# One degree count per piece: six one-hot blocks added on VectorE ahead of a narrow matmul, in a graph and attention layer on one Trainium2 core

## Chip, core and metric

The kernel runs on one NeuronCore of a Trainium2 chip. The metric is the device time of one execution in microseconds (us), as the median of several runs. The engines are called as the profile calls them: PE is TensorE, PEld its weight loads, DVE is VectorE, ACT is ScalarE, POOL is GpSimd, SP is SyncE, which issues plain DMAs.

## The reference, cut to what matters

A layer of 1250 rows of 512 features has three branches: a graph branch, an attention branch with an MLP, and a routed FFN. The change touches the graph branch alone. For each node it sums the rows of its neighbours over 20000 edges and divides by its degree, the number of edges that end in it:

```python
src, dst = edge_index[0], edge_index[1]        # dst is sorted ahead of the call
agg = jax.ops.segment_sum(x[src], dst, num_segments=num_nodes)
deg = jax.ops.segment_sum(jnp.ones_like(dst, dtype=x.dtype), dst, num_segments=num_nodes)
deg = jnp.maximum(deg, 1.0)
agg = agg / deg[:, None]
return x + alpha * (agg @ W.T + b)
...
x = x + gnn(xn) + mix(xn)          # mix: attention with exp features, projection, MLP
x = x + ffn(layernorm(x))          # a row's own weights, chosen by its first value
```

## The kernel before

**The graph branch.** The nodes stand in NT = 10 tiles of T = 125. The sorted edges stand in columns of 125. A *piece* is six such columns (`VISITS = 6`), and a tile of nodes takes three pieces here, so there are 30. Two halves of a buffer, h = 0 and 1, take turns: `ring` holds the gathered neighbour rows (each as a high and a low f16 part of 512), `oh` the six one-hot blocks of 125 edges by 125 nodes.

Four engines work on a piece. POOL copies six columns of indices and issues six indirect DMAs that gather the rows (`gather_piece`, L620 and L625). DVE makes the six one-hot blocks in one instruction (`mask_piece`, L1018), a comparison of each edge's target with the node numbers. PE (`sum_piece`) waits for the mask (`oh_ready`) and, for each of the six blocks, for that block's DMA; then it runs two wide matmuls of 512 columns (L1338), which add the neighbour rows to the sums in PSUM bank 7 (`AGG`), and one narrow matmul of one column (L1340), which adds the block's edges to the degrees in bank 4 (`DEG`). The last narrow matmul of a piece signals `used_half`; on it POOL and DVE wait before they fill that half anew. After three pieces ACT copies the sums out, PE transposes them (L1305), multiplies them with the graph weights (L1289, `gwT`), and DVE scales the result by the reciprocal degree (L1044 to L1052).

**The work around it.** The pieces are spread over the attention branch by a table written out by hand: `PIECE_AT` names for each of the 30 pieces a place, and every engine puts its part of the piece at that place in its own order. The places are `("v", 9)`, the last tile of the values; `("qk", p, j)`, right after the j-th of six products that make queries and keys of head pair p (L1297); and `("it", p, t)`, in the loop over the ten tiles of pair p. In a step of that loop PE makes the features of tile t (L1289, `kT` and `qT`), attends for the pair before (L1289, `kv`), sums the keys of tile t-1 (L1412), transposes the query features of t-1 (L1305), and then does its part of the piece. DVE in the same step takes two maxima (L1113), makes the mask of the piece, finishes attention rows of the pair before where it is their turn (L1075, L1078), and copies the transposed features out (L1085). In a `qk` place DVE first does the rest of the query or key block before (L1098), then the mask. Each engine works strictly in that order.

Of the kernel before, what the change touches and what calls it, by code (L numbers as in the profile page):

```python
# [15 lines left out]
F16 = mybir.dt.float16  # L16
# [3 lines left out]
ALU = mybir.AluOpType  # L20
ACT = mybir.ActivationFunctionType
AX = mybir.AxisListType.X
# [6 lines left out]
def up(n):  # L29

    return (n + 31) // 32 * 32
# [26 lines left out]
def build(nc, x, src, dst, alpha, gW, gb, Wqkv, bqkv, Pm, Wp, bp, W1, b1, W2, b2, g1, be1, g2, be2, FW, out):  # L58
    N, D = x.shape
    E = src.shape[0]  # L60
    T = 125
# [4 lines left out]
    VISITS, PIECES, HALVES = 6, 3, 2  # L66
# [45 lines left out]
    DEG, KV, ATT, AGG = 4, 5, 6, 7  # L112
# [85 lines left out]
    def at(name, shape, dtype, offset):  # L198
        return nc.alloc_sbuf_tensor_at(name, shape, dtype, offset=offset)

    def place(size):

        o = top[0]
        top[0] += up(size)
        return o
# [10 lines left out]
    o_x = place(HALVES * VISITS * 2 * D * 2)  # L216
    o_oh = place(HALVES * VISITS * T * 2)
    o_idx = place(HALVES * VISITS * 4)
    o_g = place(18400)
    o_kv = place(2 * 2 * FC * (DH + 1) * 4)  # L220
    QUART = C * D * 4
# [28 lines left out]
    ring = at("ring", [128, HALVES * VISITS, 2 * D], F16, o_x)  # L250
    oh = at("oh", [T, HALVES * VISITS, T], F16, o_oh)
    idx = at("idx", [128, HALVES * VISITS], I32, o_idx)

    attn = [at("attn01", [T, NT, 256], F32, o_a), at("attn23", [T, NT, 256], F32, o_h)]
    xn = at("x2", [T, NT, D], F32, o_h + ROWS // 2)
# [32 lines left out]
    def small(name, shape, dtype):  # L288
        size = 2 if dtype in (F16, BF16) else 4
        for n in shape[1:]:  # L290
            size *= n
        return at(name, shape, dtype, place(size))
# [4 lines left out]
    one16 = small("one16", [T, 2], F16)  # L297
# [76 lines left out]
    with ExitStack() as ctx:  # L374
        P = [ctx.enter_context(nc.psum_tensor(f"bank{i}", [128, 512], F32)) for i in range(8)]

        def sem(name):
            return ctx.enter_context(nc.semaphore(name))
# [16 lines left out]
        idx_set = sem("idx_set")  # L395
        pieces_asked = sem("pieces_asked")
        oh_ready = [sem(f"oh_ready{h}") for h in range(HALVES)]
        used_half = [sem(f"used_half{h}") for h in range(HALVES)]
        dve = sem("dve")
        pool = sem("pool")  # L400
# [477 lines left out]
        def _(ve):  # L878
# [130 lines left out]
            turn = [ve.alloc_register(f"dve_turn{h}") for h in range(HALVES)]  # L1009
# [3 lines left out]
            def mask_piece(u, h):  # L1013

                ve.reg_add(turn[h], turn[h], 1)
                tile_ = ve.snap(place_, min_val=0, max_val=ETP - VISITS)
                ve.wait_ge(used_half[h], turn[h])
                nc.vector.scalar_tensor_tensor(  # L1018
                    out=oh[:, h * VISITS:(h + 1) * VISITS, :],
                    in0=dcol[:, bass.ds(tile_, VISITS)].unsqueeze(2).to_broadcast([T, VISITS, T]), scalar=-float(u * T),  # L1020
                    in1=iota[:, 0:T].unsqueeze(1).to_broadcast([T, VISITS, T]), op0=ALU.add, op1=ALU.is_equal
                    ).then_inc(oh_ready[h], 1)
                ve.reg_add(place_, place_, VISITS)

            def masks(at_):

                for u, j in pieces_at(at_):
                    h = (PIECES * u + j) % HALVES
                    if j == 0:
                        ve.reg_load(place_, bounds[u:u + 1, 0:1])  # L1030
                    if j < PIECES - 1:
                        mask_piece(u, h)
                    else:
                        count = ve.value_load(bounds[u:u + 1, 1:2], min_val=1, max_val=STEPS)
                        with ve.Fori(0, count) as _i:
                            mask_piece(u, h)
# [68 lines left out]
            for p in range(PAIRS):  # L1105
                for t in range(NT):
                    for w, name in enumerate(("kf", "qf")):
                        g = 2 * (p * NT + t) + w
                        bank = filled(ve, (name, p, t))
                        if g >= 4:  # L1110
# [3 lines left out]
                                                in_=bank[0:T, :].rearrange("p (i f) -> p i f", i=2), op=ALU.max,  # L1114
                                                axis=AX, negate=True).then_inc(max_ready, 1)
# [101 lines left out]
            for j, edge in enumerate(BINS):  # L1217
                ins = nc.vector.tensor_scalar(cmp[:, j, :], hn[:, :, 0], edge, None, ALU.is_gt)
# [60 lines left out]
        def _(pe):  # L1279
# [7 lines left out]
            def product(out_, pairs):  # L1287
                for n, (a, b) in enumerate(pairs):
                    ins = nc.tensor.matmul(out_, a, b, start=(n == 0), stop=(n == len(pairs) - 1))  # L1289
                return ins  # L1290

            def split_product(out_, high_low, start=True, stop=True):

                n = 3 * len(high_low)
                for i, (ah, al, bh, bl) in enumerate(high_low):
                    for j, (a, b) in enumerate(((ah, bh), (ah, bl), (al, bh))):
                        ins = nc.tensor.matmul(out_, a, b, start=(start and i + j == 0),  # L1297
                                               stop=(stop and 3 * i + j == n - 1))
                return ins
# [23 lines left out]
            turn = [pe.alloc_register(f"pe_turn{h}") for h in range(HALVES)]  # L1323
# [6 lines left out]
            def sum_piece(u, h):  # L1330

                pe.reg_add(turn[h], turn[h], 1)
                pe.reg_add(landed[h], landed[h], 16)
                pe.wait_ge(oh_ready[h], turn[h])
                for b in range(h * VISITS, (h + 1) * VISITS):
                    pe.wait_ge(got[b], landed[h])
                    for k in range(2):
                        nc.tensor.matmul(P[AGG][0:T, :], oh[:, b, :], ring[0:T, b, k * D:(k + 1) * D], start=False,  # L1338
                                         stop=False, skip_group_check=True)
                    ins = nc.tensor.matmul(P[DEG][0:T, 0:1], oh[:, b, :], one16[:, 0:1], start=False, stop=False,  # L1340
                                           skip_group_check=True)
                ins.then_inc(used_half[h], 1)

            def zero_sum(key, width, first):
# [7 lines left out]
            def gnn(place_):  # L1352

                for u in products_at(place_):
                    evacuated(pe, ("aggT", u))
                    bank = begin(("gnn", u))
                    product(bank[0:T, :], [(aggT[:, c, :], gwT[:, c, :]) for c in range(C)]
                            ).then_inc(psum_filled, 1)
                for u in turns_at(place_):
                    evacuated(pe, ("agg", u))  # L1360
                    transposes(("aggT", u), [agg[:, c * 128:(c + 1) * 128] for c in range(C)], T, 128)
                for u, j in pieces_at(place_):
                    h = (PIECES * u + j) % HALVES
                    if j == 0:
                        zero_sum(("agg", u), D, True)
                        zero_sum(("deg", u), 1, True)
                    if j < PIECES - 1:
                        sum_piece(u, h)
                    else:
                        count = pe.value_load(bounds[u:u + 1, 1:2], min_val=1, max_val=STEPS)  # L1370
                        with pe.Fori(0, count) as _i:
                            sum_piece(u, h)
                        zero_sum(("agg", u), D, False)
                        zero_sum(("deg", u), 1, False)
# [62 lines left out]
            for p in range(PAIRS):  # L1437
                for t in range(NT + 1):
                    if t < NT:
# [3 lines left out]
                        for w, name in ((1, "kf"), (0, "qf")):  # L1443
                            bank = begin((name, p, t))
                            for i in range(2):
                                both = qkT[w][:, i, t * T:(t + 1) * T]
                                ins = product(bank[0:T, i * NF:(i + 1) * NF], [(both, pmh[:, :]), (both, pml[:, :])])
# [35 lines left out]
            for n in range(4):  # L1483
# [5 lines left out]
                if n >= 1:  # L1489
                    pe.wait_ge(w2_low, 4)  # L1490
                    for t in tiles(n - 1):
# [3 lines left out]
                        for m in range(MC):  # L1495
                            if t == GROUPS[n - 1][0]:
                                pe.wait_ge(g_split, MC * (n - 1) + m + 1)
                            w = slice(m * D, (m + 1) * D)
                            ins = split_product(bank[0:T, :], [(gh[:, m, r], gl[:, m, r], w2h[:, w], w2l[:, w])],
                                                False, m == MC - 1)  # L1500
                        ins.then_inc(psum_filled, 1)
                if n < 3:
                    cn = CH[n][1]
                    pe.wait_ge(w1_low, C)
                    for m in range(MC):
                        bank = begin(("up", n, m))
                        for c in range(C):
                            if m == 0:
                                pe.wait_ge(h2_split, C * n + c + 1)
                            w = slice(c * M + m * 128, c * M + (m + 1) * 128)  # L1510
                            ins = split_product(bank[:, 0:cn], [(w1h[:, w], w1l[:, w], h2h[:, c, 0:cn],
                                                                 h2l[:, c, 0:cn])], c == 0, c == C - 1)
# [6 lines left out]
            for t in range(NT):  # L1519
                ins = nc.tensor.matmul(bank[0:T, (t + 1) * NB:(NT + 1) * NB], onesb[:, 0:T],  # L1520
                                       boh[:, t:t + 1, :].to_broadcast([T, NT - t, NB]), start=False,
                                       stop=(t == NT - 1))
# [3 lines left out]
            for t in range(NT):  # L1526
                ins = nc.tensor.matmul(bank[:, 0:2 * SLOT_TILES], ohb[:, t, :],
                                       inv[:, t, :, :].rearrange("p w j -> p (w j)"), start=(t == 0),
                                       stop=(t == NT - 1))
# [48 lines left out]
```

## Time and profile before

| | |
|---|---|
| median of 3 runs | 676.2 us (676.11 to 677.06) |
| the profiled execution's own time | 673.89 us |
| its span, first to last instruction | 672.1 us |
| PE busy | 581.2 us, 86% |
| DVE busy | 307.2 us, 46% |
| POOL busy | 245.5 us, 37% |
| ACT busy | 204.3 us, 30% |
| mean granted TensorE clock | 0.945 of 2.4 GHz |

The profile shows one execution. Busy times are of instructions that do work; waits, registers and the issue of DMAs are not in them. Matmuls overlap in the records: two that follow each other start 0.21 to 0.23 us apart and yet are each some 0.4 us long, so spacing is read from starts. A number in square brackets behind an instruction is how long its engine sat idle before it, and for whom.

### The profile page before, as it was taken

The page shows a single profiled execution, that of the slowest core. Times are in us where ns is not written, and L with a number is a line of the kernel's source. Part 1 is how long each engine was busy: PE and PEld are TensorE (multiplying, and loading weights), DVE is VectorE, ACT ScalarE, POOL GpSimd, SP SyncE. Part 2 cuts the span into 40 slices and gives each one's busy share as a digit, 9 for nine tenths or more (in the row PEclk, how much of TensorE's full clock was granted, in tenths as well). Part 3 has the DMA queues.
Part 4 walks back from the last instruction along what each step waited for, and adds up shares of the span by engine and source line. Part 5 has one row for each costly group of instructions (what it writes and reads, how often), then busy time and mean ns, then how long its engine had stood idle before and what let it go on. Part 6 is the DMA issues. An engine that isn't in the chain of part 4 may idle for free. (4 is left out here: it accounts for less than half of the span.)

```text
span 672.1 us, 8887 instructions
## 1 busy us (share of the span) xinstructions
PE 581.2 (86%) x3220; PEld 452.5 (67%) x3220; DVE 307.2 (46%) x586; ACT 204.3 (30%) x382; POOL 245.5 (37%) x312
## 2 busy tenths in 40 slices
PE   2439989998899998999979989997999999917994
PEld 1428767776788866887759687776788888703442
DVE  5972445535354344553436362265682634250111
ACT  2950224432433332333223320146340241201110
POOL 3215164646465654465626350011000101024772
PEclk9959999999999998999979999698999999966998
DMA  8476064656465664565689630007200063664651
GB/s 230 175 227 176 18 170 140 167 147 172 132 175 158 177 173 117 144 180 153 167 223 325 209 95 15 1 1 222 58 0 1 0 205 105 236 228 154 194 184 62
DMA packets 35946, 96.04 MB, mean 143 GB/s; under 512 B 5166, under 2 KB 5406, under 8 KB 35778
## 3 DMA queue, kind: packets, MB, share of 16 engines
q0 software_dynamic: 17520, 56.58, 28.7%
q1 hardware_dynamic: 18383, 38.89, 18.9%
q8 instruction: 27, 0.44, 0.3%
q14 instruction: 16, 0.13, 0.1%
HBM read 82.64 MB, written 13.65 MB: 143 GB/s over the span
## 5 line engine op out<-in xcount | busy, mean ns | idle before, releaser
L625 POOL DMA_INDIRECT ring<-x_rows,idx x180 | 177.4, 985 | 69.6 <-issue 45.7
L1338 PE MATMUL bank<-ring,oh 125*125 125x512 f16 x360 | 97.0, 408 | 18.1 <-DVE oh L1018 17.6
L811 ACT ACTIVATE ering<-bank,nmax 125x256 f32<-125x256 f32 x160 | 62.6, 476 | 103.0 <-DVE nmax L1113 61.1
L1113 DVE TENSOR_REDUCE nmax<-bank 125x2 f32<-125x512 f32 x80 | 51.3, 684 | 56.7 <-PE bank L1289 56.6
L659 POOL TENSOR_SCALAR tmp<-mv 125x4 f32<-125x4 f32 (+1 forms) x6 | 1.5, 249 | 180.4 <-DVE mv L892 180.4
L1338 PEld LDWEIGHTS bank<-ring,oh 125*125 125x125 f16 x360 | 36.6, 142 | 36.4 <-DVE oh L1018 21.5
L1289 PE MATMUL bank<-fw,yT 128*128 x104 | 48.8, 616 | 0.8 <-issue 0.7
L620 POOL COPY idx<-icol 128x6 int32 x30 | 5.6, 188 | 118.7 <-PE bank L1340 96.7
L1289 PE MATMUL bank<-kv,eqT 128*125 128x65 f32 x320 | 42.4, 281 | 2.2 <-DVE attn L1078 2.2
L1289 PEld LDWEIGHTS bank<-kv,eqT 128*125 128x125 f32 x320 | 41.0, 201 | 3.3 <-DVE attn L1078 2.7
L1412 PE MATMUL bank<-v,ering 125*128 125x65 f32 x320 | 41.9, 274 | 0.7 <-ACT ering L811 0.7
L1412 PEld LDWEIGHTS bank<-v,ering 125*128 125x128 f32 x320 | 39.0, 192 | 1.1 <-issue 1.0
L1098 DVE SCALAR_TENSOR_TENSOR qT<-bank,prmc,qT 64x500 fp32r<-64x500 f32 (+1 forms) x24 | 15.6, 650 | 47.9 <-ACT qT L788 47.7
L1289 PE MATMUL bank<-gwT,aggT 128*125 128x512 f32 x80 | 36.4, 598 | 0.4 <-ACT aggT L720 0.4
L1085 DVE COPY eqT<-bank 128x500 f32<-128x500 f32 x40 | 27.0, 676 | 19.9 <-PE bank L1305 19.9
L1340 PEld LDWEIGHTS bank<-one,oh 125*125 125x125 f16 x180 | 25.4, 141 | 15.4 <-issue 1.9
L860 ACT ACTIVATE gf<-bank,prmc 128x500 f32<-128x500 f32 (+1 forms) x24 | 14.4, 609 | 70.4 <-PE bank L1297 70.4
L1297 PE MATMUL bank<-hTh,wqkh 128*128 128x500 f32 (+1 forms) x96 | 35.6, 371 | 0.0
L1297 PE MATMUL bank<-h2h,w1h 128*128 128x500 f32 (+1 forms) x96 | 33.9, 353 | 1.6 <-DVE h2l L1158 1.6
L1289 PEld LDWEIGHTS bank<-fw,yT 128*128 128x128 f32 x104 | 19.6, 198 | 21.7 <-issue 21.7
L1297 PE MATMUL bank<-hTl,wqkh 128*128 128x500 f32 (+1 forms) x96 | 33.9, 353 | 0.0
L1297 PE MATMUL bank<-hTh,wqkl 128*128 128x500 f32 (+1 forms) x96 | 33.8, 352 | 0.0
(223 smaller groups left out, 1224.0 us busy)
## 6 DMA issues: line engine op xcount, KB each, us to landing
fw<-in_L_ffn_W SPq DMA_DIRECT2D x3, 1024.0 KB, 7.8
fw<-in_L_ffn_W SPq DMA_DIRECT2D x1, 3072.0 KB, 13.7
ring<-x_rows,idx POOLq DMA_INDIRECT x180, 3.7
gst<-in_x SPq DMA_DIRECT2D x10, 224.0 KB
acc_kept<-gst SPq DMA_DIRECT2D x10, 224.0 KB
acc<-acc_kept SPq DMA_DIRECT2D x1, 2240.0 KB
wqk<-in_L_mix_Wqkv SPq DMA_DIRECT2D x1, 2048.0 KB, 10.0
w1s<-in_L_mix_W SPq DMA_DIRECT2D x1, 2048.0 KB, 25.3
```

The lines of the kernel that those rows point to most:

```text
L620: nc.gpsimd.tensor_copy(idx[:, h * VISITS:(h + 1) * VISITS], icol[:, bass.ds(tile_, VISITS)]).then_inc(idx_set, 1)
L625: gp.indirect_dma_start(out=ring[:, b, :].bitcast(F32), out_offset=None, in_=d_x16, in_offset=bass.IndirectOffsetOnAxis(ap=idx[:, b:b + 1] ...
L811: e = nc.scalar.activation(ering[:, 2 * (t % 2) + w, i * NF:(i + 1) * NF], bank[0:T, i * NF:(i + 1) * NF], ACT.Exp, bias=nmax[:, g % 4, i: ...
L860: read_out(nc.scalar.activation(gf[:, m, 0:cn], bank[:, 0:cn], ACT.Gelu, bias=b1c[:, m:m + 1]), ("up", n, m))
L1085: read_out(nc.vector.tensor_copy(eqT[:, :, t * T:(t + 1) * T], bank[:, 0:2 * FC * T].rearrange("p (f t) -> p f t", t=T)), ("qT", p, t))
L1098: ins = nc.vector.scalar_tensor_tensor(out=qkT[w][o, i, c0:c0 + cn], in0=bank[r, 0:cn], scalar=bqkc[r, w * C + p:w * C + p + 1], in1=qkT[w ...
L1113: nc.vector.tensor_reduce(out=nmax[:, g % 4, :], in_=bank[0:T, :].rearrange("p (i f) -> p i f", i=2), op=ALU.max, axis=AX, negate=True).th ...
L1289: ins = nc.tensor.matmul(out_, a, b, start=(n == 0), stop=(n == len(pairs) - 1))
L1297: ins = nc.tensor.matmul(out_, a, b, start=(start and i + j == 0), stop=(stop and 3 * i + j == n - 1))
L1338: nc.tensor.matmul(P[AGG][0:T, :], oh[:, b, :], ring[0:T, b, k * D:(k + 1) * D], start=False, stop=False, skip_group_check=True)
L1340: ins = nc.tensor.matmul(P[DEG][0:T, 0:1], oh[:, b, :], one16[:, 0:1], start=False, stop=False, skip_group_check=True)
L1412: ins = nc.tensor.matmul(P[bank_][:, a * (DH + 1):(a + 1) * (DH + 1)], ering[:, 2 * (t % 2), a * 128:(a + 1) * 128], v65[:, t, 2 * p + i, ...
```

## The change

VectorE gets a second instruction for each piece. After the mask it adds the six one-hot blocks, block by block, into one block of 125 edges by 125 nodes (`oh_sum`), whose entries are whole numbers up to six. It reads `oh` with the six blocks as the innermost dimension, so neighbouring reads lie T x 2 = 250 bytes apart. A new semaphore `oh_made` stands between the two, and `oh_ready`, for which PE waits, is signalled by the sum. PE runs one narrow matmul per piece, on `oh_sum`, after the six pairs of wide ones, in place of one behind each pair.

```diff
@@ build, buffers @@
+    o_sum = place(HALVES * T * 2)
...
+    oh_sum = at("oh_sum", [T, HALVES, T], F16, o_sum)
...
+        oh_made = [sem(f"oh_made{h}") for h in range(HALVES)]
@@ mask_piece, VectorE @@
                     out=oh[:, h * VISITS:(h + 1) * VISITS, :],
                     in0=dcol[:, bass.ds(tile_, VISITS)].unsqueeze(2).to_broadcast([T, VISITS, T]), scalar=-float(u * T),
                     in1=iota[:, 0:T].unsqueeze(1).to_broadcast([T, VISITS, T]), op0=ALU.add, op1=ALU.is_equal
-                    ).then_inc(oh_ready[h], 1)
+                    ).then_inc(oh_made[h], 1)
+                ve.wait_ge(oh_made[h], turn[h])
+                with nc.allow_low_precision("whole numbers up to six"):
+                    nc.vector.tensor_reduce(out=oh_sum[:, h, :],
+                                            in_=oh[:, h * VISITS:(h + 1) * VISITS, :].rearrange("p b t -> p t b"),
+                                            op=ALU.add, axis=AX).then_inc(oh_ready[h], 1)
                 ve.reg_add(place_, place_, VISITS)
@@ sum_piece, TensorE @@
                     for k in range(2):
                         nc.tensor.matmul(P[AGG][0:T, :], oh[:, b, :], ring[0:T, b, k * D:(k + 1) * D], start=False,
                                          stop=False, skip_group_check=True)
-                    ins = nc.tensor.matmul(P[DEG][0:T, 0:1], oh[:, b, :], one16[:, 0:1], start=False, stop=False,
-                                           skip_group_check=True)
+                ins = nc.tensor.matmul(P[DEG][0:T, 0:1], oh_sum[:, h, :], one16[:, 0:1], start=False, stop=False,
+                                       skip_group_check=True)
                 ins.then_inc(used_half[h], 1)
```

On DVE, in the attention loop of the first head pair around its second piece, `("it", 0, 4)`, this stands before the change (`nmax` are the maxima, `eqT` the copied features):

```order
L1113 TENSOR_REDUCE nmax<-bank 125x2 [waits bank_read2,psum_filled]
L1015 ISA
L1018 ISA [waits used_half0]
L1018 SCALAR_TENSOR_TENSOR oh<-dcol,iota 125x750
L1023 REGISTER_ALU
L1085 COPY eqT<-bank 128x4x125 [waits psum_filled]
```

And there now:

```order
L1121 TENSOR_REDUCE nmax<-bank 125x2 [waits bank_read2,psum_filled]
L1018 ISA
L1021 ISA [waits used_half0]
L1021 SCALAR_TENSOR_TENSOR oh<-dcol,iota 125x750
L1028 TENSOR_REDUCE oh_sum<-oh 125x125 [waits oh_made0]
L1031 REGISTER_ALU
L1093 COPY eqT<-bank 128x4x125 [waits psum_filled]
```

The new reduction stands between the mask and whatever DVE does next; nothing else on DVE has moved.

On PE, in the first piece of the program, at `("v", 9)`, this stands before, for the last two of its six blocks (`got` are the semaphores of the gathering DMAs):

```order
L1338 MATMUL bank<-ring,oh 125x512 [waits got4]
L1338 MATMUL bank<-ring,oh 125x512
L1340 MATMUL bank<-one_106,oh 125x1
L1338 MATMUL bank<-ring,oh 125x512 [waits got5]
L1338 MATMUL bank<-ring,oh 125x512
L1340 MATMUL bank<-one_106,oh 125x1
```

And there now:

```order
L1346 MATMUL bank<-ring,oh 125x512 [waits got4]
L1346 MATMUL bank<-ring,oh 125x512
L1346 MATMUL bank<-ring,oh 125x512 [waits got5]
L1346 MATMUL bank<-ring,oh 125x512
L1348 MATMUL bank<-one_107,oh_sum 125x1
```

Five narrow matmuls and their weight loads are gone from the piece, and the sixth reads the sum. The piece's first wide matmul waits for `oh_ready` as before, which is now the end of the sum.

## Rows read from the trace of the kernel before

**Rows 1.** The page's busy times of two engines: us, share, instructions

```profile
PE 581.2 (86%) x3220; PEld 452.5 (67%) x3220; DVE 307.2 (46%) x586; ACT 204.3 (30%) x382; POOL 245.5 (37%) x312
```

**Rows 2.** 76 to 408 us: length; PE, PEld, DVE, ACT, POOL busy; PEclk, DMA, GB/s

```profile
76.00:408.00 332.00, 311.60 (x2037) 248.51 (x2036) 156.95 (x264) 110.17 (x238) 173.15 (x207) 0.98 0.58 164
```

**Rows 3.** Waits on PE, 76 to 408 us: total, times, longest

```profile
PE bank L1338 <- DVE oh L1018: 17.6, 13, 3.2
```

**Rows 4.** Narrow matmuls by line: busy us, mean ns

```profile
L1340 PE MATMUL bank<-one,oh 125*125 125x1 f16 x180 | 30.5, 169 | 0.0
```

**Rows 5.** The second piece, DVE and PE in order of time: start, us

```profile
85.50 0.94 DVE L1018 SCALAR_TENSOR_TENSOR oh<-dcol,iota 125x750 f16<-125x750 f16 x1
...
86.49 0.65 PE L1338 MATMUL bank<-ring,oh 125*125 125x512 f16 x2 [1.27 <-DVE oh L1018]
...
86.98 0.17 PE L1340 MATMUL bank<-one,oh 125*125 125x1 f16 x1
...
87.00 0.62 PE L1338 MATMUL bank<-ring,oh 125*125 125x512 f16 x2
...
89.45 0.47 PE L1297 MATMUL bank<-hTh,wqkh 128*128 128x500 f32 x1
```

**Rows 6.** The last piece, in order of time

```profile
401.85 0.94 DVE L1018 SCALAR_TENSOR_TENSOR oh<-dcol,iota 125x750 f16<-125x750 f16 x1 [0.29 <-issue]
...
402.84 0.43 PE L1338 MATMUL bank<-ring,oh 125*125 125x512 f16 x1
```

**Rows 7.** Masks that are early, in order of time

```profile
226.80 0.94 DVE L1018 SCALAR_TENSOR_TENSOR oh<-dcol,iota 125x750 f16<-125x750 f16 x1 [0.30 <-issue]
...
228.37 0.59 PE L1338 MATMUL bank<-ring,oh 125*125 125x512 f16 x2
...
238.27 0.94 DVE L1018 SCALAR_TENSOR_TENSOR oh<-dcol,iota 125x750 f16<-125x750 f16 x1 [0.45 <-issue]
...
241.10 0.41 PE L1338 MATMUL bank<-ring,oh 125*125 125x512 f16 x1
...
357.52 0.93 DVE L1018 SCALAR_TENSOR_TENSOR oh<-dcol,iota 125x750 f16<-125x750 f16 x1
...
358.62 0.38 PE L1338 MATMUL bank<-ring,oh 125*125 125x512 f16 x1
```

**Rows 8.** Reductions on DVE by line, SBUF to SBUF: busy us, mean ns

```profile
L1231 DVE TENSOR_REDUCE cnt<-tl 125x8 f32<-125x80 f32 x1 | 0.3, 296 | 0.0
...
L1262 DVE TENSOR_REDUCE exf<-slotc 125x17 f32<-125x119 f32 x1 | 0.4, 366 | 0.0
...
L1235 DVE TENSOR_REDUCE ctl<-below 125x8 f32<-125x64 f32 x1 | 0.2, 220 | 0.0
...
L903 DVE TENSOR_REDUCE mm<-edf 40x4 f32<-40x500 f32 x1 | 0.7, 666 | 0.0
```

**Rows 9.** A reduction and the instruction that waits for it

```profile
593.47 0.27 DVE L1220 TENSOR_REDUCE mem<-cmp 125x10 f32<-125x70 f32 x1
...
593.79 0.23 DVE L1222 TENSOR_TENSOR boh<-mem,krow 125x80 bf16<-125x80 f32 x1
```

**Rows 10.** 254 to 257 us, columns as in group 2

```profile
254.00:257.00 3.00, 3.00 (x10) 1.70 (x9) 0.60 (x2) 0.00 (x0) 0.00 (x0) 0.50 0.13 52
```

**Rows 11.** Longest waits for a mask, in order of time

```profile
253.67 0.69 PE L1338 MATMUL bank<-ring,oh 125*125 125x512 f16 x1 [2.56 <-DVE oh L1018]
...
346.40 1.11 PE L1338 MATMUL bank<-ring,oh 125*125 125x512 f16 x2 [3.17 <-DVE oh L1018]
...
394.53 0.43 PE L1338 MATMUL bank<-ring,oh 125*125 125x512 f16 x1 [1.97 <-DVE oh L1018]
```

**Rows 12.** The chain that ended last: start, us, what

```profile
348.48 0.96 PE bank L1338 x2
...
359.74 11.27 DMA ring<-x_rows,idx
```

## The prediction

> **What bounds the kernel now.** I read the page first, for the engines: PE is busy for 581.2 us, 86% of the span, DVE for 46% [rows 1]. Then the stage in which the pieces lie, 76 to 408 us: PE is busy for 311.6 of 332 us, DVE for 157 [rows 2]. PE is the bound there, so its idle time is worth its full length. The view of waits says where that lies: 17.6 of the 20.4 idle microseconds are spent on the mask of a piece, in 13 waits, the longest 3.2 us [rows 3]. So a piece costs time in two ways, by PE's work in it and by a mask that comes late. The change takes from the first and adds to the second.
>
> The order of time shows how late the masks are. For the second piece DVE starts the mask at 85.50 and ends at 86.44; PE, idle for 1.27 us, starts its wide matmuls at 86.49, 0.05 us after the mask ends [rows 5]. I compared the end of the mask with the start of the wide matmuls for all 30 pieces. In 18 the distance is 0.05 or 0.06 us, from the second piece to the last, so the mask ends PE's wait or ties with PE's own work [rows 5, 6]. In five it is 0.13 to 0.17, as at 357.52, in two 0.62 or 0.63, as at 226.80, and in five at least 1.89, the least at 238.27, since PE does other work between [rows 7].
>
> **What the change removes.** 150 of the 180 narrow matmuls go, with their weight loads. Their recorded mean of 169 ns [rows 4] isn't their price, since they overlap with their neighbours. A block of two wide and one narrow takes from 86.49 or 87.00 to the next, and the whole piece from 86.49 to 89.45, 2.96 us, or 0.49 per block [rows 5]. Two wide matmuls alone: the pair's record of 0.62 us, less 0.41 for one [rows 5, 7], puts them 0.21 apart, so 0.43 for a pair. The narrow one then takes 0.06 us. It starts 0.02 us before the next wide one [rows 5], which is the lower bound; 0.07 is the upper, with 0.21 for each wide. I take 0.06: 150 x 0.06 = 9 us (3 to 10.5).
>
> **What it adds.** 30 reductions of 750 elements to 125, in front of `oh_ready`. The trace has none of this size, so their cost must be bounded. Two kinds of rows are near. Reductions that read neighbouring elements: 64 elements in 220 ns, 500 in 666 [rows 8], so 1.02 ns per element and 155 ns fixed. By these, 750 take 0.92 us, close to the mask itself, 0.94 for 750. Reductions whose innermost dimension is strided: `tl`, in steps of 32 bytes, takes 296 ns for 80 elements, `slotc`, in steps of 68 bytes, 366 for 119 [rows 8]. Against 1.02 ns per element and 155 fixed, that is 60 and 90 ns more; by the two rows themselves it is 1.8 ns per element and 152 fixed, and 750 take 1.50 us. The new one reads in steps of 250 bytes, so it is nearest to the second kind, and I take 1.50. For an upper end, I take 366 ns / 119 for each element as it stands, 3.1 ns: 2.3 us. The new instruction waits for the mask's own semaphore; the row for such a pair starts the second 0.05 us after the first ends [rows 9]. The mask is thus ready for PE D = 1.55 us later (0.97 to 2.35).
>
> The Trainium skill bears on this choice twice. "VectorE: DVE Perf Modes", in its perf-mode tier table, has `tensor_reduce` at one element per cycle whatever the type, which with its 0.96 GHz alone would be the cheap reduction, and lead to rival 1. "SBUF — State Buffer", in the note on cachelines (The DMA port swizzle), says that accesses that move to a new 16-byte line each time pay a penalty; all steps above are longer than that. The strided rows of this trace agree with the second.
>
> **Who waits.** On PE the wide matmuls of all six blocks are queued behind `oh_ready`, and all attention work behind them. In 18 pieces PE waits D more: 18 x 1.55 = 27.9 us. In five it waits D less about 0.10 of lead: 5 x 1.45 = 7.2. In two, D less 0.57: 2.0. In the last five the lead of at least 1.84 covers D: nothing, and D at its upper end would cost only one of them some 0.5. Together 37.1 us. Behind the new instruction on DVE lie the copies of transposed features and attention rows, or a query or key block. They come later by D, but PE is in its piece then, for some 2.6 us, and does not want them before its end, so I cost this at nothing; without that cover it would be up to D again in a piece. POOL's gathers start when PE ends a piece, so they move with PE; they fit already. Nothing is saved by overlap: both engines are held to each other by semaphores, so a delay in one piece moves the next piece's mask too.
>
> One delay is given back. In the chain a gather of 11.27 us, slowed by the loads of the next stage, ends at 371.0 and holds PE in the piece that began at 367.8 [rows 12]. Later arrival of PE hides that wait: about 1 us less.
>
> **The clock.** After the waits of 2.56 and 3.17 us the granted clock stood at 0.50, that is at 1.2 GHz [rows 10, 11]. After the wait of 1.97 us it stayed at full speed, as the spacing of its blocks, 0.49, shows. At the lower level a block takes 0.96 us [rows 12] in place of 0.49, so a whole piece costs 2.8 us more. Now seven more waits grow to lengths between 2.75 and 3.5 us: five that are 1.2 to 1.3 before, as at 86.49 [rows 5], one of 1.72, and the 1.97 one [rows 11]. That is beyond the shorter wait that brought the clock down. I estimate that four of seven fall and cost 2 us each: +8 us (0 to 18).
>
> **The sum.** -9 + 37.1 - 1 + 8 = +35 us. Against the profiled execution's own time of 673.9 that gives 709; it is 2.3 us below the median of 676.2, so as a median I predict **711 us**.
>
> **The rivals.**
> 1. *Slower, but by the cheap reduction.* A strided read costs no more than a dense one, D = 0.97. Then 18 x 0.97 + 5 x 0.87 + 2 x 0.40 = 22.6, less 9 and 1, and 2 to 4 for the clock, as the waits grow only to 2.2 to 2.9: +15, so 691 us. For it: the dense rows, and that all strided rows are short and of four-byte elements. Against it: they agree with each other and not with the dense ones. Chance 0.22.
> 2. *Dearer than forecast:* each strided f16 read costs more than the rows show, up to D = 2.35, or the clock falls in all seven waits and in the 2 us waits of the attention loop too. With D = 2.35 alone: 18 x 2.35 + 5 x 2.25 + 2 x 1.78 + 0.5 = 57.6, less 10, plus 12 for the clock: +60, so 736 us. Between, from 725 on. Chance 0.12.
> 3. *Not slower:* the reduction runs at several elements per cycle, as a packed f16 read might, and the 9 us of PE's work stay as a gain. It decides at D = 9 / 25 = 0.36 us, over the 25 pieces that have no cover. At D = 0.3: 18 x 0.3 + 5 x 0.2 = 6.4 less 9 and 1: -4 us, 673. Against it: the mask, of the same 750 f16 elements, takes 0.94 us, and no reduction here is below 1 ns per element. Chance 0.03.
>
> The forecast, D near 1.5, has 0.63; its own range is 702 to 724.
>
> **How the numbers follow.** 0.2% is 1.4 us, about what a measurement of this kernel can tell from no change. Rival 3 is the only one that is not slower: faster 0.03, same 0.02, slower 0.95. The range takes in the forecast's whole, down to rival 1's 691 with a little room, and leaves out rival 2 for the most part: 688 to 725.
>
> **What would show it.** In the profile after, the reduction on DVE has 30 instructions; its mean decides between 0.92 and 1.50 us. The wide matmuls start 0.05 us after it ends in about 25 pieces. PE's waits for it in this stage grow from 17.6 us to some 50. A piece on PE takes 2.65 us. The stretch of the granted clock at 0.50 grows around the places of the `qk` pieces. The stages behind 408 us keep their length. I am wrong if the mean of the reduction is outside 0.9 to 2.3 us, if a block without its narrow matmul still takes 0.49, or if PE waits elsewhere for what now stands behind the reduction on DVE.

## The result and the profile after

| | before | changed |
|---|---|---|
| median of 4 runs | 676.4 us (676.1 to 677.1) | 717.1 us (716.9 to 718.1) |
| profiled execution | 673.9 us | 718.1 us |
| its span | 672.1 us | 716.3 us |
| mean granted clock | 0.945 | 0.925 |

The ratio to the kernel before is 1.060 (95% interval 1.0585 to 1.062): 41 us slower. 711 was forecast, inside a range of 688 to 725.

These are the page's busy times after, for [rows 1]; L1346 is the wide matmul, L1348 the narrow one, L1021 the mask and L1028 the sum.

```profile
PE 590.6 (82%) x3070; PEld 451.2 (63%) x3070; DVE 351.8 (49%) x616; ACT 204.6 (29%) x382; POOL 244.9 (34%) x312
```

DVE is 44.6 us busier. PE runs 150 fewer matmuls and is still 9.4 us busier, the first sign of a lower clock. The stage of the pieces, for [rows 2], with the columns as there:

```profile
76.00:450.00 374.00, 318.55 (x1879) 245.23 (x1878) 201.50 (x294) 109.99 (x237) 172.53 (x207) 0.95 0.50 146
```

The stage takes 374 us where it took 332, and the clock in it is 0.95, not 0.98. From the wide matmuls of the first piece to those of the last it is 367.9 us (77.99 to 445.90), against 326.3 before: 41.6 of the 44.2 us of added span. The rest is 1.4 us ahead of 77.99, where the first piece now waits 1.3 us, and 1.2 us in all that follows 445.90.

PE's waits in this stage, longest total first, for [rows 3]: total us, times, longest.

```profile
PE bank L1346 <- DVE oh_sum L1028: 53.2, 25, 4.7
PE bank L1420 <- ACT ering L814: 0.7, 2, 0.6
PE bank L1297 <- DVE kT L1106: 0.6, 1, 0.6
...
```

17.6 us of waiting for the mask became 53.2 us of waiting for the sum, in exactly the 25 pieces without cover. Nothing else that PE waits for has grown. The groups by line, with every shape by itself: busy us, mean ns, idle time before it.

```profile
L1346 PE MATMUL bank<-ring,oh 125*125 125x512 f16 x360 | 102.1, 443 | 53.2 <-DVE oh_sum L1028 53.2
...
L1028 DVE TENSOR_REDUCE oh_sum<-oh 125x125 f16<-125x750 f16 x30 | 45.2, 1508 | 1.0
...
L1021 DVE SCALAR_TENSOR_TENSOR oh<-dcol,iota 125x750 f16<-125x750 f16 x30 | 28.1, 938 | 2.2 <-issue 1.8
```

The reduction takes 1.51 us, the mask as long as before. The second piece in order of time, for [rows 5]:

```profile
86.65 0.94 DVE L1021 SCALAR_TENSOR_TENSOR oh<-dcol,iota 125x750 f16<-125x750 f16 x1
87.63 1.49 DVE L1028 TENSOR_REDUCE oh_sum<-oh 125x125 f16<-125x750 f16 x1
...
89.17 4.49 PE L1346 MATMUL bank<-ring,oh 125*125 125x512 f16 x12 [2.80 <-DVE oh_sum L1028]
...
93.50 0.17 PE L1348 MATMUL bank<-one,oh_sum 125*125 125x1 f16 x1
```

The sum starts 0.04 us after the mask ends, and PE 0.05 us after the sum. PE's wait grew from 1.27 to 2.80 us, by D = 1.53. And then the twelve wide matmuls take 4.49 us. A piece at full speed needs 2.80, as this one does, which had waited 1.59 us:

```profile
119.37 2.80 PE L1346 MATMUL bank<-ring,oh 125*125 125x512 f16 x12 [1.59 <-DVE oh_sum L1028]
122.01 0.17 PE L1348 MATMUL bank<-one,oh_sum 125*125 125x1 f16 x1
122.04 0.36 PE L1297 MATMUL bank<-pmh,kT 128*125 128x256 f32 x1
```

From 119.37 to 122.04 it is 2.67 us per piece, where it was 2.96 [rows 5]. The stretches around the second piece show why that piece is slow (columns as in [rows 2], the granted clock third from the end):

```profile
86.00:90.00 4.00, 1.20 (x5) 0.47 (x4) 3.89 (x5) 1.35 (x2) 3.06 (x3) 0.97 0.68 194
90.00:93.00 3.00, 3.00 (x9) 1.59 (x8) 0.64 (x1) 0.00 (x0) 0.00 (x0) 0.50 0.38 113
93.00:96.00 3.00, 3.00 (x15) 2.46 (x14) 0.00 (x0) 0.00 (x0) 1.15 (x2) 0.97 0.00 0
```

The clock record has the fall to 0.50, 1.2 GHz, at 89.74, 0.57 us after the wait has ended, and PE does most of its piece at that level. In the eleven cases after the change the fall comes in the wait or up to 1.4 us behind it. In the clock record of the trace before there are two such stretches between the first and the last piece, 10.2 us together; after there are eleven, 41.0 us. All four runs of the changed kernel have a mean clock of 0.922 to 0.925, so the total repeats.

### The profile page after: what moved, and what is told of

Same layout as the page of the kernel before. It is cut to its first block and busy times, and to the rows that moved or that the text cites. A ratio compares the mean times of both kernels' runs of the same rounds, so it can differ in the third digit from the quotient of the medians.

```text
span 716.3 us, 8617 instructions
## 1 busy us (share of the span) xinstructions
PE 590.6 (82%) x3070; PEld 451.2 (63%) x3070; DVE 351.8 (49%) x616; ACT 204.6 (29%) x382; POOL 244.9 (34%) x312
## 5 line engine op out<-in xcount | busy, mean ns | idle before, releaser
L1346 PE MATMUL bank<-ring,oh 125*125 125x512 f16 x360 | 102.1, 443 | 53.2 <-DVE oh_sum L1028 53.2
L1346 PEld LDWEIGHTS bank<-ring,oh 125*125 125x125 f16 x360 | 53.9, 157 | 93.3 <-DVE oh_sum L1028 60.3
L1028 DVE TENSOR_REDUCE oh_sum<-oh 125x125 f16<-125x750 f16 x30 | 45.2, 1508 | 1.0
L791 ACT ACTIVATE qT<-bank,prmc 64x500 fp32r<-64x500 f32 (+1 forms) x24 | 14.5, 604 | 75.0 <-PE bank L1305 74.8
L1283 DVE TENSOR_TENSOR res<-bank,res 128x512 f32<-128x512 f32 x13 | 9.0, 692 | 53.1 <-PE bank L1297 53.1
## 6 DMA issues: line engine op xcount, KB each, us to landing
fw<-in_L_ffn_W SPq DMA_DIRECT2D x1, 3072.0 KB, 13.6
wqk<-in_L_mix_Wqkv SPq DMA_DIRECT2D x1, 2048.0 KB, 10.2
```

The costliest lines, as they stand in the source:

```text
L791: ins = nc.scalar.activation(qkT[w][r, i, c0:c0 + cn], bank[r, 0:cn], ACT.Identity, bias=bqkc[r, w * C + p:w * C + p + 1])
L1028: nc.vector.tensor_reduce(out=oh_sum[:, h, :], in_=oh[:, h * VISITS:(h + 1) * VISITS, :].rearrange("p b t -> p t b"), op=ALU.add, axis=AX) ...
```

## The experiments

Theory A, that of the prediction: PE waits for the sum, longer by D in the pieces without cover, and its clock falls in or just behind the longer waits. Theory B: the added work of DVE costs by itself, through what stands behind it. Within A it was open what makes the reduction slow, what the narrow matmuls are worth, and how much of the loss is the clock. The first four kernels ran on one chip, beside a kernel before of 675.8 us; the next four on one chip, with 676.3 us. Stage below is the time from the first wide matmul to those of the last piece.

**e1_split_wait.** Only the narrow matmul waits for the sum:

```diff
-                pe.wait_ge(oh_ready[h], turn[h])
+                pe.wait_ge(oh_made[h], turn[h])
                 for b in range(h * VISITS, (h + 1) * VISITS):
...
+                pe.wait_ge(oh_ready[h], turn[h])
                 ins = nc.tensor.matmul(P[DEG][0:T, 0:1], oh_sum[:, h, :], one16[:, 0:1], start=False, stop=False,
```

> The changed kernel with one more edit: PE's wide matmuls wait for the mask (oh_made) and only the narrow matmul at the end of the piece waits for the sum. DVE does the same work as in the changed kernel. Theory A (the 41 us are the wait of PE for the sum, and the clock that falls in it): the reduction of 1.5 us hides under the wide matmuls, some 2.6 us; PE's waits in the stage go back from 53 to some 18 us, the narrow matmuls stay saved, so 665 to 669 us. Theory B (the 45 us of added work on DVE cost by themselves, since other work stands behind them there): 690 us or more.

Measured: 668.8 us, ratio 0.990 (0.988 to 0.992). Its second piece, in order of time:

```profile
86.23 0.94 DVE L1021 SCALAR_TENSOR_TENSOR oh<-dcol,iota 125x750 f16<-125x750 f16 x1
87.21 1.51 DVE L1028 TENSOR_REDUCE oh_sum<-oh 125x125 f16<-125x750 f16 x1
...
87.23 2.80 PE L1346 MATMUL bank<-ring,oh 125*125 125x512 f16 x12 [1.28 <-DVE oh L1021]
...
89.87 0.17 PE L1349 MATMUL bank<-one,oh_sum 125*125 125x1 f16 x1
89.89 0.47 PE L1305 MATMUL bank<-hTh,wqkh 128*128 128x500 f32 x1
```

The sum ends at 88.72, while the wide matmuls run; the narrow one, which is wanted at 89.87, finds it ready. PE waits 17.8 us for masks in this kernel, as before, and DVE spends 45.6 us on sums, as in the changed one. So with the same work on DVE the change costs 41 us or gains 7, by what waits for the sum; up to 1.7 of the 7 are the clock, which is low for 6.8 us here and was for 10.2. Theory B falls.

**e2_dense_sum.** The same number of elements, read side by side; its degrees aren't the reference's:

```diff
-                                            in_=oh[:, h * VISITS:(h + 1) * VISITS, :].rearrange("p b t -> p t b"),
+                                            in_=oh[:, h * VISITS:(h + 1) * VISITS, :].rearrange("p b t -> p (b t)")
+                                            .rearrange("p (t b) -> p t b", b=VISITS),
```

> The changed kernel with the reduction reading neighbouring elements: it adds each six elements that lie side by side, so the degrees are not those of the reference; number of elements, types and place are the same. If the stride of 250 bytes is what makes the reduction slow, it takes 0.92 us in place of 1.51, 25 waits shrink by 0.6 us and the clock falls less often: 688 to 698 us. If a reduction to 125 results of f16 costs this in any order of reading: 717 us.

Measured: 698.2 us, ratio 1.031 (1.028 to 1.034). Its reduction, by line:

```profile
L1028 DVE TENSOR_REDUCE oh_sum<-oh 125x125 f16<-125x750 f16 x30 | 28.1, 935 | 1.0
```

0.94 us in place of 1.51, the waits 38.8 us in place of 53.2, and seven stretches at 1.2 GHz, 30.7 us, in place of eleven. The order of reading is thus worth 19 of the 41 us. This is nearly the kernel of the prediction's rival 1, for which it gave 691: it had the waits at 40 (17.6 + 22.6) and the clock too cheap, at 2 to 4 us, where 20.5 us more at half speed are worth up to 10. Which waits bring the clock down isn't decided by their length alone, as two of its pieces show: the one after a wait of 1.56 us ran for the most part at 1.2 GHz, the one after 2.94 us at full speed.

```profile
125.90 4.49 PE L1347 MATMUL bank<-ring,oh 125*125 125x512 f16 x12 [1.56 <-DVE oh_sum L1028]
...
418.22 2.80 PE L1347 MATMUL bank<-ring,oh 125*125 125x512 f16 x12 [2.94 <-DVE oh_sum L1028]
```

**e3_no_sum.** The kernel before with one narrow matmul per piece, on the sixth block only, and no sum:

```diff
-                    ins = nc.tensor.matmul(P[DEG][0:T, 0:1], oh[:, b, :], one16[:, 0:1], start=False, stop=False,
-                                           skip_group_check=True)
+                ins = nc.tensor.matmul(P[DEG][0:T, 0:1], oh[:, b, :], one16[:, 0:1], start=False, stop=False,
+                                       skip_group_check=True)
```

> The kernel before with one narrow matmul per piece, on the sixth block, and no sum anywhere, so that the degrees count only a sixth of the edges. It shows what the 150 narrow matmuls are worth by themselves. If each takes 0.06 us of PE: 9 us less, 667 us. If they lie in the shadow of the wide ones (0.02 us each): 673 us. If PE only waits longer for the masks in their place: 676 us.

Measured: 670.3 us, ratio 0.991 (0.989 to 0.993): 5.5 us less, between the two values expected. The stage says more: 316.0 us, 10.3 less than before, with the same 17.6 us of waits. The low clock takes 3.4 us in place of 10.2, which is worth up to 3.4, so the narrow matmuls give 7 to 10. The two stretches of before, by the waits of 2.56 and 3.17 us, are both gone, and one has come behind the wait of 1.97 us, though these three waits are as long as before. What follows the stage is 5.7 us longer, for the most part for a reason that lies in the values. With other degrees, other rows go to other expert weights, and the last stage has one tile more:

```profile
L1275 DVE TENSOR_TENSOR res<-bank,res 128x512 f32<-128x512 f32 x14 | 9.7, 692 | 56.7 <-PE bank L1289 56.7
```

These are 14, where the kernel before has 13. A tile there takes PE 3.9 us in the chain; the other 1.8 us are not explained. So the whole time of this kernel isn't to be compared, only its stage. (e2, whose degrees are wrong too, has 13.)

**e4_sum_unused.** The sum ahead of `oh_ready` stays, and PE runs six narrow matmuls on the blocks:

```diff
-                ins = nc.tensor.matmul(P[DEG][0:T, 0:1], oh_sum[:, h, :], one16[:, 0:1], start=False, stop=False,
-                                       skip_group_check=True)
+                    ins = nc.tensor.matmul(P[DEG][0:T, 0:1], oh[:, b, :], one16[:, 0:1], start=False, stop=False,
+                                           skip_group_check=True)
```

> The other part of the change alone: DVE makes the sum and signals oh_ready behind it, but PE still runs six narrow matmuls on the six blocks and never reads the sum. Theory A: the waits cost what they cost in the changed kernel, and PE's 9 us come back: 724 to 728 us. If the narrow matmuls were free: 717 us.

Measured: 732.6 us, ratio 1.083 (1.081 to 1.086), 15.5 us above the changed kernel, and so 5 to 9 above what was expected. PE's waits for the sum are 53.0 us, the same. But this trace has 14 stretches at 1.2 GHz in the stage, 54.6 us together; one of them:

```profile
121.00:124.00 3.00, 3.00 (x11) 1.81 (x10) 0.24 (x1) 0.00 (x0) 0.00 (x0) 0.50 0.26 76
```

13.6 us more at half speed are worth up to 6.8. With 9 for the narrow matmuls that makes 15.8. The waits are as long as in the changed kernel; the narrow matmuls, and the moments at which the waits lie, are what differs. So the number of falls isn't fixed by the lengths of the waits.

**e5_filler.** The changed kernel, with PE adding zeros while it would wait. `FILL` gives the number of matmuls for 14 pieces, 5 to 18 each:

```diff
+                for _ in range(fill):
+                    nc.tensor.matmul(P[AGG][0:T, :], iota[:, 0:T], zero16[:, 0:1].to_broadcast([T, D]), start=False,
+                                     stop=False, skip_group_check=True)
                 pe.wait_ge(oh_ready[h], turn[h])
```

> The changed kernel, and ahead of 14 of its 30 pieces PE runs matmuls of 512 columns that add zeros to the sums (5 to 18 of them, 141 in all, each piece's number some 0.4 us shorter than its wait in the changed kernel's trace), where it had sat idle for 1.6 to 4.7 us. The sum ends as late as before, so the waits aren't shortened, only filled. Theory A, in its part on the clock: PE stays at 2.4 GHz in these pieces, the eleven stretches at 1.2 GHz between the first and the last piece become two or three, and the time falls by 11 to 15 us: 702 to 706 us. If the granted clock is only a companion of the waits and costs nothing: 717 us, or more by what the fillers overrun.

Measured: 701.2 us, ratio 1.038 (1.033 to 1.043): 16 us less than the changed kernel, for 142 matmuls more (the expectation miscounts them as 141). The second piece on PE:

```profile
86.49 2.34 PE L1344 MATMUL bank<-zero,iota 125*125 125x512 f16 x10
89.45 2.80 PE L1350 MATMUL bank<-ring,oh 125*125 125x512 f16 x12 [0.62 <-DVE oh_sum L1029]
92.09 0.17 PE L1352 MATMUL bank<-one,oh_sum 125*125 125x1 f16 x1
```

PE still can't start before the sum, but the piece takes 2.80 us, not 4.49. From the end of PE's work ahead of a piece to its first wide matmul, fillers taken as waiting, the 30 pieces have 54.5 us in this trace and 54.7 in the changed kernel's, so the fillers shortened no wait. One stretch at the low clock is left, 3.4 us, and the stage is 350.3 us, 17.6 shorter. 37.6 us less at half speed are worth up to 18.8. This settles the clock's share: some 16 us of the 41 by the time, 17.6 by the stage, are the clock; the rest, some 25, is the wait less what the narrow matmuls give. One wait that had no filler, of 1.77 us, brought the clock down here and had not in the changed kernel.

**e6_strides.** The kernel of e1 with seven more reductions behind the last piece; steps of `s_` elements:

```diff
+            for s_ in (1, 2, 4, 6, 8, 16, 125):
+                whole = oh[:, :, :].rearrange("p b t -> p (b t)")
+                seen = bass.AP(tensor=whole.tensor, offset=whole.offset, ap=[list(whole.ap[0]), [1, T], [s_, VISITS]])
+                with nc.allow_low_precision("whole numbers up to six"):
+                    link(nc.vector.tensor_reduce(out=oh_sum[:, 0, :], in_=seen, op=ALU.add, axis=AX))
```

> The kernel of e1, and behind the last piece DVE makes seven more reductions of 750 f16 elements to 125 of the one-hot buffer, whose results aren't used: the six elements of a sum lie 1, 2, 4, 6, 8, 16 and 125 elements apart (2 to 250 bytes), and neighbouring sums start one element apart. One look, for the seven durations alone. If each read that moves to another line of 16 bytes pays: some 0.93 us at 2 to 4 bytes, rising between, and 1.5 us from 16 bytes on. If any stride but one element costs the same: 1.5 us from 4 bytes on. If the cost grows with distance: more at 250 bytes than at 16.

Measured: one run, 673.7 us. The seven in order of time, from a step of 2 bytes to one of 250; start us, us:

```profile
415.02 0.93 DVE L1158 TENSOR_REDUCE oh_sum<-oh 125x125 f16<-125x750 f16 x1
415.98 0.94 DVE L1158 TENSOR_REDUCE oh_sum<-oh 125x125 f16<-125x750 f16 x1
416.95 0.94 DVE L1158 TENSOR_REDUCE oh_sum<-oh 125x125 f16<-125x750 f16 x1
417.92 1.20 DVE L1158 TENSOR_REDUCE oh_sum<-oh 125x125 f16<-125x750 f16 x1
419.16 1.49 DVE L1158 TENSOR_REDUCE oh_sum<-oh 125x125 f16<-125x750 f16 x1
420.68 1.48 DVE L1158 TENSOR_REDUCE oh_sum<-oh 125x125 f16<-125x750 f16 x1
422.20 1.51 DVE L1158 TENSOR_REDUCE oh_sum<-oh 125x125 f16<-125x750 f16 x1
```

Up to 8 bytes the step is free, at 12 it costs 0.27 us, from 16 bytes on 0.55 to 0.58, and distance beyond that costs next to nothing. The Trainium skill's "SBUF — State Buffer" (The DMA port swizzle, the note on cachelines) has the rule for this: an access that moves to a new 16-byte line pays, and two hits in a line are needed to hide it. At 8 bytes there are two accesses to a line, at 16 only one, and the durations agree at both. The same note puts the free stride at eight bf16 elements; here, with f16, steps of up to four elements were free and eight, 16 bytes, took 1.49 us, so there the measurement decides.

**e7_split_early and e8_before_early.** In the places among the query and key products, DVE makes the mask one block earlier, ahead of the rest of the block before, for which it waits on ACT. e7 is e1 with this, e8 the kernel before with it:

```diff
+                masks(("qk", p, js[0]))
                 for j in js:
                     n, w = qk_groups[j]
                     c0, cn = CH[n]
-                    masks(("qk", p, j))
+                    if j + 1 in js:
+                        masks(("qk", p, j + 1))
```

> The kernel of e1, and in the places among the query and key products DVE makes a mask one block earlier, ahead of the rest of the block before (L1106), for which it waits on ACT. That takes away the waits for a mask there, seven of 1.2 to 1.3 us and longer, of the 17.8 us of e1. Expected if these waits are worth their length: 8 to 12 us less than e1, 657 to 661 us. If another wait takes their place (the rest of the block, later by the mask and the sum, 2.5 us): 668 us or more.

> The kernel before with the same earlier masks and no sum. If the waits are worth their length: 8 to 12 us less than the kernel before, 664 to 668 us, and e7 below it by the 7 us that e1 had. If not: 676 us.

Measured: e7 657.0 us, ratio 0.973 (0.968 to 0.977); e8 662.7 us, ratio 0.980 (0.976 to 0.984). PE's waits for masks in e7 and in e8:

```profile
PE bank L1348 <- DVE oh L1021: 9.1, 8, 3.2
```

```profile
PE bank L1340 <- DVE oh L1018: 8.9, 7, 3.2
```

17.8 us became 9.1, and 17.6 became 8.9; six waits went, not seven. e8 gained 13.6 us from 8.7 us less waiting, somewhat more than expected; the low clock takes less as well, 3.4 us in place of 10.2. e7 is 5.7 us below e8, so the sum of this change, once it is off PE's path, is still worth nearly what e1 showed. e7 is the fastest kernel of this study, 19 us below the kernel before.

## Why the prediction was right, and where it was not

- **Where the bound lies.** Right: the stage of the pieces took all but some 2.6 us of the loss, and the waits for the mask are PE's only ones that grew.
- **What the narrow matmuls give.** 9 us were forecast. The piece went from 2.96 to 2.67 us, 30 x 0.29 = 8.7, and the stage of e3 gives 7 to 10.
- **The cost of the reduction.** Right, and with it D: 1.50 us forecast from two strided rows [rows 8], 1.51 measured; D 1.55 forecast, 1.53 in the second piece. The strided rows gave 0.78 ns more per element than the dense ones, on 80 and 119 elements; e6 has 0.75 to 0.77 on 750. The choice between the two kinds of rows decided the forecast: rival 1, which took the dense ones, gave 691.
- **Who waits.** 37.1 us more of waiting were forecast; it is 53.2 - 17.6 = 35.6, in 25 pieces, as said. The work behind the sum on DVE was costed at nothing, and e1, which keeps all of it, bears that out nearly: its stage is 318.7 us, against 316.0 in e3, which makes no sum, and up to 1.7 of the difference are the clock. At most some 1 us is left.
- **The DMA wait that is given back.** In line with it, no wait on a gather is left in the list of PE's waits after, and the piece that it held, 3.75 us long before, takes 2.67; 0.8 us of that is the wait. No run tested it alone.
- **The clock: here a step failed.** The term "+8 us", from "four of seven fall and cost 2 us each", was too small. The seven waits that grew to 2.74 to 3.52 us all brought the clock down, and two of the attention loop, of 2.01 and 2.14 us, did so too. With the two of before that makes eleven, 30.7 us more at 1.2 GHz, worth up to 15.4; e5 took back 16 us by filling these waits. What failed is the number of falls: nine in place of four, worth up to 1.7 us each, where 2 were said. It still lay within the term's own range, 0 to 18. Part of it was to set the bound at the shorter of the two waits that had fallen before, 2.56 us, as if shorter ones were safe. The row of 1.97 us at full speed [rows 11] was one instance: in e1 and e3 the clock fell behind that same wait. After the change it fell by a wait of 2.01 us and stayed up by one of 2.25, as the two rows below show. With 16 in place of 8 the forecast would have been 719, against 717.1 measured; the waits, 1.5 us below their forecast, take back a part. The total was within 6 us because every other term held, and not because the rule for the clock was right: by the waits of e2 and e3 their lengths alone don't tell which ones fall. The falls are those of the second clause of rival 2, which was put at 725 us and up; with D at 1.53 they came to 717.

```profile
158.18 0.69 PE L1346 MATMUL bank<-ring,oh 125*125 125x512 f16 x1 [2.01 <-DVE oh_sum L1028]
```

```profile
142.18 0.43 PE L1346 MATMUL bank<-ring,oh 125*125 125x512 f16 x1 [2.25 <-DVE oh_sum L1028]
```

(0.69 us is the record of one wide matmul at the low clock, 0.43 at the full one; both are from the changed kernel's order of time.)

Of the 44 us of added span the account is then: waits for the mask or sum +35.6, the wait on a gather -0.8, narrow matmuls -9, clock +15 to 18; some 1 to 3 us stay open.

## What to carry to other kernels

An instruction that is put between a producer and the engine that bounds the kernel costs its full length wherever the bounding engine already waits, however idle its own engine is; give the main consumer the signal of the first result and only the late consumer that of the second. e1 did this with two lines and turned 41 us of loss into 7 us of gain. Where an added wait on PE brings the granted clock down, count the clock as well: here up to 1.7 us for each new low stretch, as much as the added wait of 1.53. And before anything else look whether the instruction that waits in front of the producer (here the rest of a query or key block, which waits on ACT) can't simply go behind it: that was worth 12 to 14 us, more than all the narrow matmuls together.

## What the runs showed of the hardware

- A reduction on DVE of 750 f16 elements in SBUF takes 0.93 to 0.94 us up to a step of 8 bytes, 1.20 at 12, and 1.48 to 1.51 from 16 to 250 bytes.
- Whether the granted clock falls by a wait of PE isn't decided by its length alone. In the changed kernel a wait of 2.01 us came with 1.2 GHz and one of 2.25 us did not; in e2 one of 1.56 us did and one of 2.94 us did not. The same wait can go either way: that of 3.17 us brought the clock down in the kernel before and not in e1 or e3. With the same 53 us of waits for the sum, e4 had 14 stretches at 1.2 GHz where the changed kernel had eleven. Why a given wait does it stays open.
- A narrow matmul of one column with its own weights takes 0.06 us of PE between wide ones (2.96 us for a piece with six, 2.67 with one), a third of its record of 0.17 us.
